# A graph network on one core: the attention layer reordered, a GCN pass interleaved, eight turns per loop

### What does this kernel compute?

```python
def _gcn_conv(x, edge_index, edge_weight, W, b):
    ...
    norm = dis[row] * ew * dis[col]
    h = x @ W.T
    msg = h[row] * norm[:, None]
    out = jax.ops.segment_sum(msg, col, num_segments=n)
    return out + b
def _block(x, edge_index, edge_weight, g, bln, W, b):
    h = _layer_norm(x, g, bln)
    h = _gcn_conv(h, edge_index, edge_weight, W, b)
    return x + jax.nn.relu(h)
...
# the attention layer
h = (x @ gat_W).reshape(n, H, C1)
logits = jax.nn.leaky_relu(a_src[src] + a_dst[dst], negative_slope=0.2)
alpha = _segment_softmax(logits, dst, n)
msg = h[src] * alpha[:, :, None]
x1 = jax.ops.segment_sum(msg, dst, num_segments=n).reshape(n, H * C1) + gat_bias
x1 = _prelu(x1, prelu1_a)
q = x1 @ Wq + bq
k = x1 @ Wk + bk
v = x1 @ Wv + bv
logits2 = jnp.einsum('ec,ec->e', q[d2], k[s2]) * scale
alpha2 = _segment_softmax(logits2, d2, n)
out = jax.ops.segment_sum(v[s2] * alpha2[:, None], d2, num_segments=n)
out = out + x1 @ Wskip + bskip
return _prelu(out, prelu2_a)
```

### Which lines change?

`softmax_layer` becomes `gat_layer`, for the attention layer alone. The scores of group `k + 1` are multiplied at the end of turn `k`, quarter by quarter after the transposes of its one-hot matrices. VectorE's turn is: logits and maxima of group `k`, with the node step of group `k - 1` cut into four pieces between them, all 16 one-hots of group `k + 1`, the exponents' arguments, the rest of the node step, and the weighted rows of group `k`. The weighted rows `Gp` have two copies. ScalarE takes over the expanded masks (`mkx`), the node's own weighted row (`v2`), the carry factor (`pf`) and the weights' column in `Gp`. In the second GCN pass the node products stand between quarters of the aggregation, one behind it, and ScalarE's result is evicted after the aggregate. The loops of the attention and transformer layers hold eight turns (`NLOOP`).

```diff
+NLOOP = 8
 ...
 # GCN passes, TensorE
-            steps = 2 if layer == 1 else 6
+            between = {0: (0, 1)} if layer == 1 else {0: (0, 1), 4: (2,), 8: (3,), 12: (4,)}
+            behind = () if layer == 1 else (5,)
 ...
-                        for j in range(steps):
-                            step(w, j)
-                        pe.wait_ge(s_ev, w + 1)
-                        hold(m, pe)
                         for u in range(UW):
+                            for j in between.get(u, ()):
+                                step(w, j)
+                            if u == 0:
+                                pe.wait_ge(s_ev, w + 1)
+                                hold(m, pe)
 ...
                         last.then_inc(s_ohu, QW)
+                        for j in behind:
+                            step(w, j)
 # attention layer, VectorE (the new body, cut)
+            def weigh(b, q):
+                us = slice(q * QW, q * QW + QW)
+                part = lambda t_: heads(t_[:, :, 0:ROW])[:, us, :, 0:HC]
+                nc.vector.tensor_tensor(part(Gp[:, b % 2]), part(G[:, b]), uh(p)[:, us].unsqueeze(3).broadcast_to([P, QW, H, HC]),
+                                        ALU.mult).then_inc(s_gp, 1)
+            def body(k, kq, kh, b):
 ...
+                    nc.vector.tensor_tensor(uh(L[:]), heads(G[:, b, :, 0:ROW])[:, :, :, HC],
+                                            psA[:, 0:H * UW].rearrange("p (u h) -> p u h", h=H), ALU.add).then_inc(s_L, 1)
 ...
+                    nc.vector.tensor_tensor_scan(flat(W[:])[:, ::-1], flat(mkx[:, 1]), flat(F[:])[:, ::-1], -BIG,
                                                  ALU.add, ALU.max).then_inc(s_s1, 1)
+                if agg:
+                    node_maxima(n1)
 ...
+                if agg:
+                    node_factors(n1)
+                if lead:
+                    dve.wait_ge(s_relx, k + 2)
+                    for q in range(NQ):
+                        one_hot(k + 1, b + 1, q)
 ...
+                if agg:
+                    node_rows(n1)
+                    node_prelu(n1)
+                    aggregate_more(k - 1, nwin1, xb1, xb + nwin - 1 + xb1)
 ...
+                    for q in range(NQ):
+                        weigh(b, q)
 # attention layer, TensorE
+                if agg:
+                    for q in range(3):
+                        add(q)
+                if logits:
                     pe.wait_ge(s_s1, k + 1)
 ...
+                if agg:
+                    add(3)
                 if logits:
                     pe.wait_ge(s_s2, k + 1)
 ...
                 if lead:
-                    turn_hot(oh[:, (b + 1) % 2], (k + 1) * NQ, s_oh, s_T, s_oT)
+                    khn = kh + (b % 2)
+                    turn_hot(k + 1, b + 1, 0)
+                    turn_hot(k + 1, b + 1, 1)
+                    score(k + 1, khn, b + 1, 0)
+                    turn_hot(k + 1, b + 1, 2)
+                    score(k + 1, khn, b + 1, 1)
+                    turn_hot(k + 1, b + 1, 3)
+                    score(k + 1, khn, b + 1, 2)
+                    score(k + 1, khn, b + 1, 3)
+                if agg:
+                    node_turn(n1)
+                    node_multiply(n1)
 # transformer layer
-            with eng.Fori(0, (NGW - 4) // NBW) as t:
-                for j in range(3, 3 + NBW):
-                    body(t * NBW + j, t + j // NBW, t * 2 + j // 2, j % NBW)
+            with eng.Fori(0, (NGW - 4) // NLOOP) as t:
+                for j in range(3, 3 + NLOOP):
+                    body(t * NLOOP + j, t * (NLOOP // NBW) + j // NBW, t * (NLOOP // 2) + j // 2, j % NBW)
```

More of the change, by code:

```diff
@@ L732, in _ @@
                         last.then_inc(s_ohu, QW)
+                        for j in behind:
+                            step(w, j)
             base, = load_wide(nc, m, pe, NGW, ("base",))
-            for j in range(steps):
+            for j in range(2 if layer == 1 else 6):
                 step(base, j)
@@ L773, in _, with gat_layer @@
             node(base)
[L776 to L786, removed]
+            if layer == 2:
+                result(base)
+def gat_layer(nc, m):
+    tag = "g3_"
+    LD, ST, NQ = 16, 32, UW // QW
     GL = UW * 16
+    SW = HC + 1
     with ExitStack() as c:
@@ L835, in softmax_layer, with parts @@
         cols = lambda t_, k: t_[:, bass.ds(k * UW, UW)]
+        KN = 9
         def passes(eng, body):
-            body(0, 0, 0, 0, agg=False)
-            with eng.Fori(0, (NGW - 1) // NBW) as t:
-                for j in range(1, NBW + 1):
-                    body(t * NBW + j, t + j // NBW, t * 2 + j // 2, j % NBW)
-            for k in range((NGW - 1) // NBW * NBW + 1, NGW):
-                body(k, k // NBW, k // 2, k % NBW, lead=k < NGW - 1)
-            body(NGW, NGW // NBW, NGW // 2, NGW % NBW, logits=False, lead=False)
+            body(0, 0, 0, 0)
+            with eng.Fori(0, (NGW - 1) // NLOOP) as t:
+                for j in range(1, NLOOP + 1):
+                    body(t * NLOOP + j, t * (NLOOP // NBW) + j // NBW, t * (NLOOP // 2) + j // 2, j % NBW)
+            for k in range((NGW - 1) // NLOOP * NLOOP + 1, NGW + 1):
+                body(k, k // NBW, k // 2, k % NBW)
+        def parts(k):
+            if not isinstance(k, int):
+                return True, True, True
+            return k < NGW, k >= 1, k + 1 < NGW
         @block.gpsimd
@@ L939, in _ @@
         def _(dve):
-            yk, yn, yx = Tally(dve, s_chain), Tally(dve, s_node), Tally(dve, s_xch)
-            def one_hot(k, b, quads):
-                for qd in quads:
-                    if not (isinstance(k, int) and k < 2):
-                        dve.wait_ge(s_aq if gat else s_gp, (k - 2) * NQ + qd + 1)
-                        hold(m, dve)
-                    for u in range(qd * QW, qd * QW + QW):
-                        last = hot(b, u)
-                    last.then_inc(s_oh, 1)
@@ L951, in hot, with one_hot @@
-            def hot(b, u):
-                return nc.vector.tensor_scalar(oh[:, b % 2, u, :], m.iota[:], relx[:, u:u + 1], None, ALU.is_equal)
+            y = Tally(dve, s_node)
+            def one_hot(k, b, q):
+                if not (isinstance(k, int) and k < 2):
+                    dve.wait_ge(s_aq, (k - 2) * NQ + q + 1)
+                    hold(m, dve)
+                for u in range(q * QW, q * QW + QW):
+                    last = nc.vector.tensor_scalar(oh[:, b % 2, u, :], m.iota[:], relx[:, u:u + 1], None, ALU.is_equal)
+                last.then_inc(s_oh, 1)
@@ L994, in node_gat, with node_rows @@
-                y.chain(nc.vector.tensor_tensor(wide(v), sums[:, :, 0:HC], each(e[:, 0]), ALU.mult))
-                dve.sem_inc(s_red, 1)
-                y.chain(nc.vector.tensor_tensor(wide(v2), mine[:, :, 0:HC], each(e[:, 1]), ALU.mult))
-                dve.sem_inc(s_used, 1)
-                y.chain(nc.vector.tensor_tensor(v[:], v[:], v2[:], ALU.add))
+                nc.vector.tensor_tensor(e[:], e[:], rs[:].unsqueeze(1).broadcast_to([P, 2, H]), ALU.mult).then_inc(s_e, 1)
+            def node_rows(n):
+                y.at(n * KN + 8)
+                sums = hv(stage[:, 0:ROW])
+                dve.wait_ge(s_e, n + 1)
+                dve.wait_ge(s_used, n + 1)
+                hold(m, dve)
+                for h in range(H):
+                    last = nc.vector.scalar_tensor_tensor(v[:, h * HC:h * HC + HC], sums[:, h, 0:HC], e[:, 0, h:h + 1],
+                                                          v2[:, h * HC:h * HC + HC], ALU.mult, ALU.add)
+                last.then_inc(s_red, 1)
+                dve.wait_ge(s_red, n + 1)
+                hold(m, dve)
@@ L1067, in body @@
-            def body(k, kq, kh, b, logits=True, agg=True, lead=True):
+                        node_all(xb + k + i)
+                        hold(m, dve)
+            def weigh(b, q):
[3 more added lines that the diff above has]
+                                        ALU.mult).then_inc(s_gp, 1)
@@ L1089, in body @@
-                if lead and not gat:
-                    dve.wait_ge(s_oh, (k + 1) * NQ)
-                    yk.chain(nc.vector.tensor_copy(relx[:], cols(m.relW, k + 1)))
-                for u in range(UW):
-                    if logits and not gat:
-                        dve.wait_ge(s_pa, k * UW + u + 1)
-                        if u >= 2:
-                            dve.wait_ge(s_pu, k * UW + u - 1)
-                        weigh_columns(k, b, u, L, 2, s_pu)
-                    if lead and not gat:
-                        if u % QW == 0 and agg:
-                            dve.wait_ge(s_gp, (k - 1) * NQ + u // QW + 1)
-                            hold(m, dve)
-                        last = hot(b + 1, u)
-                        if u % QW == QW - 1:
-                            last.then_inc(s_oh, 1)
-                    if agg and not gat and u == 10:
-                        node_out(base1)
@@ L1119, in body @@
                                                  ALU.add, ALU.max).then_inc(s_s1, 1)
```

(187 more changed lines are left out.)

534 lines of the change are left out of this document (179 added, 355 removed).

### What did one profiled run look like?

One profiled execution on the slowest core, in us unless ns is written; L12 is line 12 of the kernel. 1 busy time (PEld: TensorE's weight loads), 2 busy tenths in 40 slices (PEclk: granted clock), 3 DMA queues, 4 the chain that ended last, 5 costly groups with the idle time before them and its releaser, 6 DMA issues. The chain is left out here.

```text
span 5068.3 us, 77690 instructions
## 1 busy us (share of the span) xinstructions
PE 3792.3 (75%) x16038; PEld 2830.3 (56%) x16039; DVE 2616.1 (52%) x9965; ACT 873.7 (17%) x2343; POOL 3225.0 (64%) x3401
## 2 busy tenths in 40 slices
PE   2466666666767767767688888887869888888898
PEld 2244444443444544444566666666746666666666
DVE  8544444443333333333566666666745555555554
ACT  4100000000111111111111111111113333333333
POOL 3577777776777776662776666666437665566662
PEclk7778777777777777777788888878879999999999
DMA  5544444444444444442444444444224443344332
GB/s 158 139 129 131 130 131 129 129 133 115 135 133 132 135 132 123 124 126 63 115 125 113 107 109 104 105 106 108 79 67 129 118 112 105 104 110 109 107 107 57
DMA packets 323559, 585.83 MB, mean 116 GB/s; under 512 B 82891, under 2 KB 216070, under 8 KB 322950
## 3 DMA queue, kind: packets, MB, share of 16 engines
q0 software_dynamic: 159744, 440.25, 32.3%
q1 hardware_dynamic: 144153, 125.73, 8.1%
q10 hardware_dynamic: 19056, 12.87, 0.9%
HBM read 514.81 MB, written 63.78 MB: 114 GB/s over the span
## 5 line engine op out<-in xcount | busy, mean ns | idle before, releaser
L558 POOL DMA_INDIRECT g_G<-t,srcI x1664 | 1589.9, 955 | 550.2 <-issue 500.5
L729 PE MATMUL g_ps<-g_G,g_oh 128*128 128x256 f32 x3328 | 981.9, 453 | 262.9 <-DMA g_G<-t,srcI 239.4
L1520 POOL DMA_INDIRECT g_G<-t,srcI x832 | 792.1, 952 | 452.0 <-PE g_ps L1862 232.3
L859 POOL DMA_INDIRECT g_G<-t,srcI x832 | 801.5, 963 | 416.6 <-issue 242.1
L729 PEld LDWEIGHTS g_ps<-g_G,g_oh 128*128 128x128 f32 x3328 | 751.6, 231 | 501.6 <-issue 260.5
L612 DVE TENSOR_SCALAR g_oh<-iota,g_relx,g_wx 128x128 f32<-128x128 f32 x1664 | 461.0, 361 | 333.4 <-PE g_ps L729 319.9
L1851 PE MATMUL g_psA<-g_win,g_ohT 128*128 128x257 f32 x1664 | 539.2, 408 | 108.9 <-issue 74.3
L1601 DVE CUSTOM_DVE_ANT_0 g_junk<-g_G,g_psA 128x257 f32<-128x257 f32 x832 | 350.9, 422 | 507.9 <-PE g_psA L1851 392.3
L1862 PE MATMUL g_ps<-g_G,g_oh 128*128 128x257 f32 x1664 | 515.0, 393 | 44.3 <-ACT g_stage L1970 44.3
L1258 PE MATMUL g_ps<-g_Gp,g_oh 128*128 128x264 f32 x1664 | 519.1, 473 | 0.0
L1258 PEld LDWEIGHTS g_ps<-g_Gp,g_oh 128*128 128x128 f32 x1664 | 385.1, 240 | 84.8
(11 more groups left out here) (289 smaller groups left out, 4250.0 us busy)
## 6 DMA issues: line engine op xcount, KB each, us to landing
g_G<-t,srcI POOLq DMA_INDIRECT x3328, 2.8
g_own<-t SPq DMA_DIRECT2D x159, 128.0 KB
t<-g_t SPq DMA_DIRECT2D x53, 132.0 KB
g_rec<-t SPq DMA_DIRECT2D x53, 132.0 KB
g_rec<-h SPq DMA_DIRECT2D x53, 128.5 KB
x<-g_o SPq DMA_DIRECT2D x53, 128.5 KB
g_rec<-x SPq DMA_DIRECT2D x53, 128.5 KB
t<-g_t4r SPq DMA_DIRECT2D x53, 128.5 KB
```

Source lines behind the costliest of these rows:

```text
L558: pool.indirect_dma_start(G[:, b, u, :], None, table, IOA(ap=m.srcI[:, g * UW + u:g * UW + u + 1], axis=0)).then_inc(s_g[b][u // QW], 16)
L729: last = nc.tensor.matmul(ps[:, 0:D], oh[:, u, :], G[:, b, u, :], start=(u == 0), stop=(u == UW - 1))
L859: pool.indirect_dma_start(G[:, b, u, :], None, table, IOA(ap=m.srcI[:, g * UW + u:g * UW + u + 1], axis=0)).then_inc(s_g[b], 16)
L1520: pool.indirect_dma_start(G[:, b, u, :], None, m.t4, IOA(ap=m.srcI[:, g * UW + u:g * UW + u + 1], axis=0)).then_inc(s_g[b][u // QW], 16)
```

### What were the times without the change?

| | us |
|---|---|
| time, median of 3 runs (lowest to highest) | 5070.54 (5068.86 to 5072.62) |
| the profiled execution: its own time / its span | 5070.05 / 5068.3 |
| TensorE busy | 3792.3 (75%) |
| GpSimd busy (gathers almost alone) | 3225.0 (64%) |
| VectorE busy | 2616.1 (52%) |
| ScalarE busy | 873.7 (17%) |
| mean granted TensorE clock, share of full | 0.817 |

### What happened to the run time?

| | before | changed |
|---|---|---|
| time, median of 4 runs, us (lowest to highest) | 5071.58 (5068.86 to 5073.89) | 4888.38 (4882.48 to 4901.68) |
| span of the profiled execution, us | 5068.3 | 4880.7 |
| TensorE busy, us | 3792.3 | 3754.0 |
| VectorE busy, us | 2616.1 | 2521.0 |
| ScalarE busy, us | 873.7 | 964.9 |

What follows compares the result with a forecast made beforehand. Gathers set a floor of about 20.0 us a group; the engine chain held the second GCN pass and attention layer above it. Savings of 170, 75 and 35 us sum to 280 us, giving 4790 us, range 4710 to 4890.

Steps and rivals of the forecast that it cites:

- 170 us in the attention layer: Attention layer: most waits go and edges halve, 21 to 21.5 us a group against 24.6, saving about 170 us.
- 75 in the second GCN pass: Second GCN pass: reaches the gather floor; about 75 us saved, since its first half already runs at the gathers' pace.
- 35 in the transformer layer: Transformer layer, changed only in its loop: six edges fewer at 6 to 7 us of issue gap, about 35 us.
- The floor: Gather pace as lower limit: 80 gathers finish in 100 us, so a group of 16 takes at least about 20.0 us.
- The full 52 x 1.9 = 99 us: Second GCN pass: the most that reaching the gather floor could save, 52 groups at 1.9 us each.
- TensorE's work a turn in the attention layer would shrink a little: Attention layer: TensorE's 20.5 us of work a turn shrinks a little, helping reach 21 to 21.5 us a group.
- six loop edges fewer at 6 to 7 us: Transformer layer: six loop edges go, each worth 6 to 7 us of issue gap, about 35 us together.
- The way to the other side: Attention layer: VectorE's longer order makes turns 3 us longer, costing 155 us against 110 gained, about 5115 us; slower 0.04.

### Why was the prediction right in direction and too large in size?

The forecast was 4790 us from three savings: 170 us in the attention layer, 75 in the second GCN pass, 35 in the transformer layer. The measured 4888.4 us lies inside the range of 4710 to 4890 by 1.6 us; 183 us were saved of 280. That it lies inside is luck in part: by the traces the attention layer fell 143 us short (27 of 170), while the second GCN pass with 103 us and the transformer layer with 49 gave 43 us more than forecast, and parts that the forecast did not name gave 9.

**Main cause of the measured saving: the second GCN pass reaches the gathers' pace.** With the interleaved node products alone the kernel took 4961.9 us, where the kernel before took 5078.1 beside it, 116 us less; in the traces the pass ends 103 to 107 us earlier. Its groups went from 22.2 to 20.1 us, and its gathers from 73 to 80 in 100 us, the rate of the first GCN pass. TensorE, which before waited for VectorE and ScalarE 6.5 us a group and never for a gather, now waits for the gathers 2.7 us a group. The floor was as forecast; the 75 us were mis-sized. They left out most of the pass's first half, because the gathers already ran at their pace there. They did (79 in 100 us from 1.4 to 1.5 ms), but only ahead into free buffers: the groups were finished every 22 us from the start, and the pass ends with the last of them. The full 52 x 1.9 = 99 us was the right term. What the forecast did not have is that TensorE's granted clock in this pass rose from 0.71 to 0.93, so that its own work fell from 15.8 to 13.7 us a group beside the waits.

**The step that failed: that TensorE's work a turn in the attention layer would shrink a little, so that without waits a turn takes 21 to 21.5 us.** The waits did go: TensorE's idle time in the layer fell from 214 to 108 us. But the same matmuls took 1118 us instead of 1039, as the granted clock in the layer fell from 0.82 to 0.74, and a mean turn went from 24.57 to 24.05 us only. Where the lower clock lasted less long, the forecast came out: two turns next to each other, with the same 103 matmuls and 1.6 to 1.8 us of idle time, took 21.4 us at a granted clock of 0.84 and 25.8 at 0.67. What TensorE does at the lower of its two levels, 1.2 GHz, begins during the score matmuls, which stream 4 columns behind a whole weight load, or right behind them, and ends in the middle of the aggregation. Before, the aggregation stood directly behind the scores; now node transposes, a wait of 0.66 us for ScalarE and the node products stand between, and run at the lower level too (666 ns against 380). That the clock is what holds the layer is shown by streaming 64 columns instead of 4 in each score matmul of the changed kernel, with 60 columns of zeros: the clock rose to 0.87, the layer shrank from 1226 to 1134 us and the kernel took 4777 us. That is 119 us under the layer of the kernel before, of the 170 forecast, with a mean turn of 22.2 us; VectorE's weighted rows, for which TensorE then waits 25 us in 40 turns, are part of the rest. The old order was not run with 64 columns, so what the new order alone is worth at that clock stays open. The Trainium skill, "TensorE: Matmul & The Clock Gate", Part 1, says that the lower clock is the default and that activity of the array releases it. The run with 64 columns agrees in direction: the scores streamed more and the clock rose from 0.74 to 0.87.

With the new attention layer alone, in loops of four, its layer took 1261 us against 1253: the order, the second copy of the weighted rows and the work given to ScalarE are together worth nothing here at this clock. The 27 us that the layer did gain come with the loops of eight: the changed kernel with loops of four had 1263 us in the layer.

**The transformer layer: right in sign, with a mechanism that was half of it.** Forecast were six loop edges fewer at 6 to 7 us, 35 us; it became 49 us shorter. Edges explain part: the changed kernel with loops of four took 1229 us there, with loops of eight 1208. The other 28 us are there even when nothing of this layer is changed but what stands ahead of it: with the new attention layer alone it went from 1258 to 1229 us. They stand in the turn ahead of each loop edge, where VectorE had an issue gap of 3.0 to 4.1 us and TensorE waited for it; with the new attention layer that gap is 1.3 us, and the 12 turns take 272 us instead of 301. That this comes from where VectorE's code lies is likely, not shown. For TensorE it is shown that the place of its code decides, and that it can turn the sign: loops of eight alone made the kernel slower, 5111 against 5078 us, with an issue gap of 1.2 to 4 us at the start of nearly every turn of this layer; 96 more instructions on TensorE ahead of it, which do nothing useful, made that kernel 95 us faster, 5017 us. The forecast priced an edge and did not ask where the longer loop's code would lie.

**The way to the other side** that was named, VectorE's longer serial order delaying logits or weighted rows, did not occur in the changed kernel: VectorE stands still 4.9 us a turn ahead of its row scans, in the main until TensorE has turned the row maxima, and TensorE waited for the weighted rows 1.3 us in 41 turns.

### What carries over to other kernels?

When waits are filled on TensorE, price the work that moves at the clock that holds where it lands, not where it stood: compare the mean time of one and the same matmul in both places. The price can go either way: the node products of the second GCN pass got faster where they were moved (from 634 to 712 ns down to 379 to 441), those of the attention layer slower (from 380 to 666). Where a stretch shows a low granted clock though TensorE looks busy (0.74 at 91% here), try wider matmuls where hardly any columns follow a weight load: here 64 columns instead of 4 cost 2% of the matmuls' time and brought the stretch to 0.87. When a loop is unrolled further, look for issue gaps at the start of its turns, on every engine that the turn hangs on, before the saving of the edges is believed, and measure each part of a change of several parts alone: here the second largest part of the saving came from a program that had hardly changed.

### What did the runs show of the hardware that was not expected?

The time of an unchanged program depended on what stands ahead of it: the transformer layer with loops of eight took 1311.7 us, and 1222.7 us with 96 more TensorE instructions ahead of it; with loops of four 1257.6 us, and 1229 us with the new attention program ahead of it (64 TensorE instructions longer, and another one on VectorE, where the gap was). Only the first pair changes nothing but the place of one engine's code. The Trainium skill, "Advanced Engine Details and Errata", under ISA Cache, says that TensorE's instruction cache holds 128 KB in lines of 16 KB, 256 instructions each. By that a shift by 96 instructions moves the turns against the lines' borders, which would fit; no run here shows the lines themselves, and only this one shift of loops of eight was tried.

A score matmul that streams 64 columns cost hardly more than one that streams 4 (132 ns against 129 each, in turns where the clock had not yet fallen). The weight loads between them have the same median in both runs, 192 ns as recorded, so that the load sets the time would fit; it was not tried by itself.
